# Function tables loaded by hand, and new places for the steps, in the attention of a decoder layer's last stage

### What does this kernel compute?

```python
nx = _rmsnorm(X, g1)                                   # X is layer-normalized x
Q = (nx @ Wq.T).reshape(B, S, H, dk).transpose(0, 2, 1, 3)   # H = 4, dk = 64
Kc = nx @ Wkc.T
Vc = nx @ Wvc.T
scores = jnp.einsum('bhsd,btd->bhst', Q, Kc) * scale
attn = jax.nn.softmax(scores, axis=-1)
out = jnp.einsum('bhst,btd->bhsd', attn, Vc)
X = X + out.transpose(0, 2, 1, 3).reshape(B, S, d) @ Wo.T
nx = _rmsnorm(X, g2)
rw = jax.nn.softmax(nx.reshape(-1, d) @ Wr.T + expert_bias, axis=-1)
topw, topi = jax.lax.top_k(rw, TOP_K)                  # 2 of 8 experts
shared = _swiglu(xf, sW1, sW2, sW3)                    # silu(x W1) * (x W3) W2
...
```

### Which lines change?

The table of places moves out of the function and gets new numbers. A helper `need` loads a function table by hand when another one is loaded: `natural_log_exp_and_others` (which has the logarithm and the exponential) ahead of the logarithm, `exp_and_others` ahead of the hyperbolic tangent. The exponentials of the scores and of the router ask for no table; both sets have that function. The experts' stage loads `exp_and_others` once at its start. The constant of 46 per batch is the same.

```diff
+MOE_TURN = 46.0
+MOE_PLACE = {
+    ("PE", "XT"): (2.989, -2.955),
+    ("PE", "QK"): (5.89, 3.743, 9.467),
+    ("PE", "V"): (7.566,),
+    ("PE", "MX"): (15.91, 20.687, 25.056, 30.46, 32.976, 34.868, 37.532, 44.587),
+    ("PE", "S"): (51.314, 53.931, 64.212, 70.136, 77, 79.736, 81.71, 87.651),
+    ("PE", "AV"): (65.635, 70.101, 63.605, 77.673, 83.356, 74.345, 92.002, 72.724),
+    ("PE", "PU"): (73.716, 80.501, 97.011, 94.22),
+    ("PE", "WO"): (105.561, 97.922),
...
+    ("ACT", "N4"): (-2.804,),
+    ("ACT", "S"): (52.028, 59.573, 67.827, 68.989, 74.403, 77.881, 87.262, 89.461),
+    ("ACT", "NORM"): (82.203, 95.441),
+    ("ACT", "H1"): (142.487, 147.318),
+    ("DVE", "N4"): (1.057,),
+    ("DVE", "MX"): (27.332, 26.771, 32.082, 38.85, 39.468, 41.897, 45.535, 33.71),
...
-    TURN = 46.0
-    PLACE = {
-        ("PE", "XT"): (0, 0.01), ("PE", "QK"): (5.1, 5.11, 7.9), ("PE", "V"): (13.72,),
-        ("PE", "MX"): (14.58, 18.08, 20.72, 29.11, 31.41, 35.32, 37.99, 40.82), ("PE", "NM"): (44.96,),
-        ("PE", "S"): (51.29, 61.8, 65.06, 71.48, 77.1, 78.75, 81.31, 83.77), ("PE", "AV"): (66.29, 70.12, 76.22, 77.54, 82.48, 84.02, 84.57, 88.38),
-        ("PE", "PU"): (75.7, 79.67, 91.39, 93.33), ("PE", "WO"): (107.68, 110.95), ("PE", "FT"): (125.96, 129.51), ("PE", "RT"): (131.78,),
...
-        ("ACT", "N4"): (-1.73,), ("ACT", "QK"): (7.73, 9.93, 13.41), ("ACT", "V"): (13.72,), ("ACT", "NM"): (45.27,),
-        ("ACT", "S"): (60.41, 63.24, 68.15, 73.53, 77.11, 81.3, 83.76, 84.97), ("ACT", "PC"): (78.08,), ("ACT", "NORM"): (84.83, 97.35),
-        ("ACT", "YS"): (91.66, 103.51), ("ACT", "F1"): (116.25,), ("ACT", "F3"): (119.92,), ("ACT", "H1"): (139.86, 149.38),
...
-        ("DVE", "N1"): (-41.2,), ("DVE", "N4"): (-0,), ("DVE", "XT"): (2.76, 3.53), ("DVE", "QK"): (7.89, 9.94, 13.41),
-        ("DVE", "MX"): (14.59, 20.72, 28.45, 31.39, 34.22, 36.5, 39.09, 42.33), ("DVE", "NORM"): (89.36, 100.31), ("DVE", "WO"): (108.57, 116.24),
...
     def scalar_program(eng):
+        loaded = "natural_log_exp_and_others"
+
+        def need(table_set):
+
+            nonlocal loaded
+            if loaded != table_set:
+                eng.preload_act_table_set(table_set)
+                loaded = table_set
+
...
                 after(eng, s_y, 2 * b + pair)
+                need("natural_log_exp_and_others")
                 eng.activation(RS[:, :], pu[:, :], ACT.Ln).then_inc(s_ln, 1)
                 eng.wait_ge(s_ln, 2 * b + pair + 1)
                 eng.activation(RS[:, :], RS[:, :], ACT.Exp, scale=-1.0).then_inc(s_rc, 1)
...
                 after(eng, s_hlo, 2 * b)
+                need("exp_and_others")
                 eng.activation(TH[:, c, :], pb[1 - c][:, :], ACT.Tanh, scale=0.5 / WS).then_inc(s_th, 1)
...
+        eng.preload_act_table_set("exp_and_others")
         rows_out(0)
         for p in range(NP + 2):
```

More of the change, by code:

```diff
@@ L1946, in normal_low @@
                                      in1=self.n16[0][:, t, :], op0=ALU.mult, op1=ALU.subtract).then_inc(self.s_nlo, 1)
+MOE_TURN = 46.0
[4 more added lines that the diff above has]
+    ("PE", "MX"): (15.91, 20.687, 25.056, 30.46, 32.976, 34.868, 37.532, 44.587),
+    ("PE", "NM"): (47.552,),
+    ("PE", "S"): (51.314, 53.931, 64.212, 70.136, 77, 79.736, 81.71, 87.651),
+    ("PE", "AV"): (65.635, 70.101, 63.605, 77.673, 83.356, 74.345, 92.002, 72.724),
+    ("PE", "PU"): (73.716, 80.501, 97.011, 94.22),
+    ("PE", "WO"): (105.561, 97.922),
+    ("PE", "FT"): (121.371, 128.047),
+    ("PE", "RT"): (136.34,),
+    ("PE", "H1"): (140.058, 144.18),
+    ("PE", "H3"): (147.019, 149.392),
+    ("PE", "O"): (163.602, 164.798),
+    ("PE", "RK"): (167.381,),
+    ("ACT", "N4"): (-2.804,),
+    ("ACT", "QK"): (7.446, 2.783, 13.973),
+    ("ACT", "V"): (13.22,),
+    ("ACT", "NM"): (48.557,),
+    ("ACT", "S"): (52.028, 59.573, 67.827, 68.989, 74.403, 77.881, 87.262, 89.461),
+    ("ACT", "PC"): (77.338,),
+    ("ACT", "NORM"): (82.203, 95.441),
+    ("ACT", "YS"): (96.726, 103.393),
+    ("ACT", "F1"): (114.262,),
+    ("ACT", "F3"): (120.082,),
+    ("ACT", "H1"): (142.487, 147.318),
+    ("ACT", "H3"): (155.347, 153.859),
+    ("ACT", "R1"): (147.239,),
+    ("ACT", "R3"): (162.509,),
+    ("ACT", "SPLIT"): (17.321, -14.576),
+    ("DVE", "N1"): (-39.541,),
+    ("DVE", "N4"): (1.057,),
+    ("DVE", "XT"): (2.089, -1.152),
+    ("DVE", "QK"): (8.113, 14.053, 20.312),
+    ("DVE", "MX"): (27.332, 26.771, 32.082, 38.85, 39.468, 41.897, 45.535, 33.71),
+    ("DVE", "NORM"): (93.763, 102.313),
+    ("DVE", "WO"): (114.133, 95.847),
+    ("DVE", "F3"): (130.199,),
+    ("DVE", "FT"): (130.95, 135.751),
+    ("DVE", "RT"): (142.758,),
+    ("DVE", "H1"): (132.951, 152.612),
+    ("DVE", "H3"): (130.649, 139.72),
+    ("DVE", "O"): (172.164, 166.147),
+    ("DVE", "R1"): (151.775,),
+    ("DVE", "R2"): (170.043,),
+    ("DVE", "R3"): (179.404,),
+    ("DVE", "RK"): (173.358,),
+    ("DVE", "SPLIT"): (52.125, 34.791),
+    ("POOL", "NP1"): (-32.33,),
+    ("POOL", "NP2"): (-1.164,),
+    ("POOL", "YS"): (102.953, 105.419),
+    ("POOL", "NP3"): (122.493,),
+    ("POOL", "XR"): (135.768,),
+    ("POOL", "H3"): (160.878, 158.76),
+    ("POOL", "SC"): (183.808, 196.858, 190.891, 197.586),
+    ("POOL", "AD"): (72.671, 77.15, 96.411, 95.249),
+    ("SP", "MR"): (36.513,),
+}
@@ L2079, in group_end @@
         return next((n for n, g in enumerate(groups) if b == g.first + g.count - 1), None)
-    TURN = 46.0
-    PLACE = {
[6 rows of a table removed]
-        ("ACT", "S"): (60.41, 63.24, 68.15, 73.53, 77.11, 81.3, 83.76, 84.97), ("ACT", "PC"): (78.08,), ("ACT", "NORM"): (84.83, 97.35),
-        ("ACT", "YS"): (91.66, 103.51), ("ACT", "F1"): (116.25,), ("ACT", "F3"): (119.92,), ("ACT", "H1"): (139.86, 149.38),
-        ("ACT", "H3"): (153.12, 159.41), ("ACT", "R1"): (151.56,), ("ACT", "R3"): (171.64,), ("ACT", "SPLIT"): (20.41, -8.45),
-        ("DVE", "N1"): (-41.2,), ("DVE", "N4"): (-0,), ("DVE", "XT"): (2.76, 3.53), ("DVE", "QK"): (7.89, 9.94, 13.41),
-        ("DVE", "MX"): (14.59, 20.72, 28.45, 31.39, 34.22, 36.5, 39.09, 42.33), ("DVE", "NORM"): (89.36, 100.31), ("DVE", "WO"): (108.57, 116.24),
[L2098 to L2105, removed]
     GAP = 1.0
@@ L2112, in at @@
         if step == "TB":
-            return b * TURN + PLACE["DVE", "RK"][0] + 0.1 + GAP * i
+            return b * MOE_TURN + MOE_PLACE["DVE", "RK"][0] + 0.1 + GAP * i
         if step in ("TL", "LD"):
-            return (groups[1].first - 1) * TURN + PLACE["DVE", "RK"][0] + GAP * Tables.STEPS + (0.01 if step == "TL" else 1.0)
-        return b * TURN + PLACE[engine, step][i]
+            return (groups[1].first - 1) * MOE_TURN + MOE_PLACE["DVE", "RK"][0] + GAP * Tables.STEPS + (0.01 if step == "TL" else 1.0)
+        return b * MOE_TURN + MOE_PLACE[engine, step][i]
     def at_split(engine, n):
@@ L2121, in at_split @@
         if n < SHARED - ATT:
-            return PLACE["PE", "MX"][0] + 6 * n + (1.3 if engine == "DVE" else 0)
+            return MOE_PLACE["PE", "MX"][0] + 6 * n + (1.3 if engine == "DVE" else 0)
         n -= SHARED - ATT
-        return (n // 2 + 1) * TURN + PLACE[engine, "SPLIT"][n % 2]
+        return (n // 2 + 1) * MOE_TURN + MOE_PLACE[engine, "SPLIT"][n % 2]
     def over(thread, first=0):
```

### What does the profiler show before the change?

How to read it: one execution, slowest core, us unless ns; L and a number is a source line. 1 busy time by engine, 2 the same in 40 slices (tenths; PEclk the granted TensorE clock), 3 DMA queues, 4 the chain that set the end, 5 groups by cost and what they waited for, 6 DMA issues and landing times. The chain is left out here.

```text
span 1903.9 us, 46707 instructions
## 1 busy us (share of the span) xinstructions
PE 1742.9 (92%) x16915; PEld 993.3 (52%) x16915; DVE 1403.2 (74%) x3433; ACT 1177.5 (62%) x2285; POOL 1099.9 (58%) x1102
## 2 busy tenths in 40 slices
PE   6999999999999999987999999987998999799994
PEld 4667666776667676753333333322333434356663
DVE  5877676766667676647788888866799897867677
ACT  2766565655556565536788888883666666445552
POOL 3677665666666566654444443123667776657665
PEclk8999999999999999989999999997999999899997
DMA  6433333222323333143222233201001111234465
GB/s 197 114 69 68 68 68 68 66 56 60 71 64 68 69 79 68 46 86 67 61 58 57 52 67 57 51 11 40 23 24 48 48 51 35 70 87 141 117 214 203
DMA packets 102546, 141.38 MB, mean 74 GB/s; under 512 B 16400, under 2 KB 66352, under 8 KB 102320
## 3 DMA queue, kind: packets, MB, share of 16 engines
q1 hardware_dynamic: 95408, 119.44, 26.4%
q0 software_dynamic: 6912, 18.95, 2.8%
HBM read 53.77 MB, written 33.90 MB: 46 GB/s over the span
## 5 line engine op out<-in xcount | busy, mean ns | idle before, releaser
L827 POOL TENSOR_TENSOR a_P_lo<-a_PR,a_P_hi 128x384 f16<-128x384 f32 (+1 forms) x384 | 379.3, 1003 | 271.0 <-ACT a_PR L636 125.3
L1477 DVE TENSOR_REDUCE x_NM<-x_pm 128x1 f32<-128x512 f32 x512 | 321.4, 683 | 70.6 <-PE x_pm L1214 67.8
L745 DVE CUSTOM_DVE_ANT_0 a_pm<-a_pm,a_causal 128x128 f32<-128x128 f32 (+3 forms) x512 | 243.1, 511 | 134.2 <-PE a_pm L516 130.2
L1397 ACT ACTIVATE x_PR<-x_pS 128x512 f32<-128x512 f32 x512 | 283.6, 595 | 65.5 <-PE x_pS L1230 60.6
L636 ACT ACTIVATE a_PR<-a_pS 128x384 f32<-128x384 f32 (+1 forms) x384 | 202.2, 527 | 150.7 <-PE a_pS L540 146.0
L639 ACT ACTIVATE a_P_hi<-a_pS 128x384 f16<-128x384 f32 (+1 forms) x384 | 203.4, 530 | 26.7 <-PE a_pa L559 26.6
L516 PE MATMUL a_pm<-a_KA,a_QA 128*128 128x128 f16 (+3 forms) x512 | 124.9, 304 | 40.7 <-issue 20.7
L1242 PE MATMUL x_pa<-x_PR,x_V 128*32 128x256 f32 x2048 | 159.6, 394 | 0.1
L538 PE MATMUL a_pS<-a_QA,a_KA 128*128 128x512 f16 (+3 forms) x512 | 152.8, 302 | 2.4 <-ACT a_P_hi L639 1.7
L539 PE MATMUL a_pS<-a_QB,a_KB 128*128 128x512 f16 (+3 forms) x512 | 148.2, 302 | 0.0
L557 PE MATMUL a_pa<-a_V_hi,a_P_hi 128*128 128x65 f16 x1280 | 135.8, 194 | 0.9 <-POOL a_P_lo L827 0.8
(11 more groups left out here) (418 smaller groups left out, 5063.1 us busy)
## 6 DMA issues: line engine op xcount, KB each, us to landing
a_QA<-a_nat_q_hi SPq DMA_DIRECT2D x128, 128.0 KB, 2.3
first_keys<-sent SPq DMA_DIRECT2D x80, 129.0 KB
a_KA<-a_nat_k_hi SPq DMA_DIRECT2D x64, 128.0 KB, 2.3
a_KA<-a_nat_k_lo SPq DMA_DIRECT2D x64, 128.0 KB, 2.4
a_QB<-a_nat_q_lo SPq DMA_DIRECT2D x64, 128.0 KB, 2.3
a_KB<-a_nat_k_hi SPq DMA_DIRECT2D x64, 128.0 KB, 2.3
e_ga<-back SPq DMA_DIRECT2D x16, 512.0 KB, 6.4
first_keys<-in_w SPq DMA_DIRECT2D x12, 512.0 KB, 3.8
```

What stands on the lines that cost most here:

```text
L745: eng.tensor_tensor_reduce(out=pm[i % 2][:, 0:n], in0=pm[i % 2][:, 0:n], in1=causal[:, T - n:T], scale=1.0, scalar=NEG, op0=ALU.add, op1=A ...
L827: eng.tensor_tensor(P16[1][:, m % RH, 0:n], PR[:, m % RF, 0:n], P16[0][:, m % RH, 0:n], ALU.subtract).then_inc(s_el, 1)
L1397: eng.activation(PR[:, kc, j, :], pS[i % 2][:, :], ACT.Exp, scale=SCALE).then_inc(s_e, 1)
L1477: eng.tensor_reduce(NM[:, v % 2, c:c + 1], ring_bank("max", v, n)[:, :], AX.X, ALU.max, negate=True).then_inc(s_red, 1)
```

### How long did it take before?

| what | us |
|---|---|
| time, median of 3 executions (lowest, highest) | 1910.51 (1899.76, 1911.28) |
| span of the profiled execution | 1903.9 |
| PE busy, share of the span | 1742.9 (92%) |
| DVE busy | 1403.2 (74%) |
| ACT busy | 1177.5 (62%) |
| POOL busy | 1099.9 (58%) |

### What was predicted before the run?

The prediction took TensorE to bound the last stage's attention, busy 42.9 to 43.5 of 46 us. It summed -5 - 5 + 1 = -9 against 1910.5, so about 1901 us, 1884 to 1922 in 8 of 10 cases.

### Did it help?

New time over old: 0.9958, so close to no change.

| | before | after |
|---|---|---|
| median of 13 executions, us | 1906.12 | 1896.88 |
| lowest to highest, us | 1899.76 to 1916.44 | 1891.28 to 1904.38 |
| ratio after / before, 95% interval | | 0.9958 (0.9941 to 0.9975) |
| span of the profiled execution, us | 1903.9 | 1902.6 |

The change is worth 0.42% by the ratio (1906.12 x 0.0042 = 8.0 us); the medians differ by 9.2 us. The two profiled executions differ by only 1.3 us (the one after is the slowest of its 13), and that is a matter of the stages ahead, whose code is the same: the first matmul of the changed stage starts at 1285.40 us before and at 1292.65 us after, 7.25 us later. So the traces are read from that matmul on. From it to the first matmul of the experts' stage is "the stage" in what follows: 396.41 us before, 386.75 us after. From there to the end: 222.1 us before, 223.2 after.

What follows compares the result with a forecast made beforehand.

Steps and rivals of the forecast that it cites:

- Two loads a turn are left of four, 20 us of ScalarE less: Last stage's attention: one set for both functions and the new places remove two 1.28 us table loads, 2.6 us a turn.
- The loads can come back where TensorE waits for ScalarE, 5 us: Last stage's attention: TensorE waits 10.5 us ahead of scores, 2.0 ahead of weighted values; 5 us of that counted as gain.
- The prediction's own rule: Last stage's attention: TensorE bounds the turn, so ScalarE's time counts only where TensorE waits for it or what follows it.
- TensorE's wait for the low part of the normalized rows falls by 5 us: Last stage's attention: turning placed at 2.99, producing step at 1.06, both formerly 0; 5 us of the 14.9 us wait saved.
- One more load in the experts' stage, 1 us: Ahead of the experts' stage's work: one extra table load of 1.3 us, entered as +1 in the sum.
- The way to the other side: Last stage's attention: new order upsets TensorE-VectorE balance, each of eight turns stalls 3 us more, 1930 us; slower by over 1%: 0.15.

### Why was the prediction right in its number and not in its reasons?

The forecast was 1901 us, a gain of 9 us against 1910.5 measured by then; the measured ratio is 0.9958, a gain of 8.0 us against 1906.1. The main cause of the gain is the new order of the instructions, and not the tables: with the new places alone, and the compiler's own loads, the ratio to the kernel before was 0.9925 (0.9903 to 0.9947), with the hand-written loads alone and the old places 1.0003 (0.9988 to 1.0019). That the number came out is luck: the forecast added -5 us for loads, -5 for one wait and +1 for one more load, of which the runs show about 0, -1 and +0.6, and the 8 us came from what was not in the sum. "The stage" below is the last stage's attention, from its first matmul to the first of the experts.

**Two loads a turn are left of four, 20 us of ScalarE less. Wrong.** There are 27 loads in the stage before and 27 after, 34.6 us of ScalarE each time. The step that failed was reading the order off the places. The second norm has the place 95.441, which is 3.44 in its turn, ahead of the tangent at 4.49. But within one thread the steps run in sequence, and the norm stands behind the first pair's copy (`YS`) with the place 96.726, so it comes at 4.73, behind that tangent. The order on ScalarE is norm, tangent, norm, tangent, and each needs the other's table. The count before was off as well: 13 of the 16 logarithms had a load ahead of them and 13 one behind, not all 16. The Trainium skill, "ScalarE: Activation LUTs", section "Table sets: the hidden batching unit", asks to batch calls by set and says that a logarithm followed by an exponential needs one load, since one set has both. The trace agrees with the second part (no load stands between them any more, 13 did before), and the first part is what this order did not reach.

**The loads can come back where TensorE waits for ScalarE, 5 us. Wrong, about 0.** With the tangent replaced by a copy and no load left in the stage, ScalarE was 33.5 us lighter than after the change and the stage 1.1 us shorter. The waits of TensorE's weight loads for the exponentials were 12.5 us before and 11.4 after the change. ScalarE has slack here (about 29 of 44 us busy in a turn), so the loads lie in time that it would otherwise wait. The prediction's own rule, that ScalarE's time counts only where TensorE waits for it, stood; the price put on it did not.

**TensorE's wait for the low part of the normalized rows falls by 5 us. Wrong, 1 us.** It was 14.9 us and is 13.9. The new places put TensorE's turning of these rows 1.9 us further behind VectorE's making them (2.99 and 1.06 in place of 0 and 0), but the making takes longer, 5.39 us instead of 4.66 for the four pieces of a batch: the first piece, 0.47 us when nothing holds it, took up to 2.58 us before, beside one of GpSimd's adds, and up to 4.23 after, beside two of them.

**One more load in the experts' stage, 1 us. Of that size.** The load of 1.28 us is on the chain that ended last, and it sets the copy behind it back by 0.6 us (1.26 us behind the stage's first matmul instead of 0.64). From that matmul to the end the traces show 222.1 us before and 223.2 after, but this is not the load alone: four traces without it have 222.1 to 224.0 us, three with it 223.2 to 224.0.

**What brought the 8 us instead.** The stage fell from 396.4 to 386.8 us. The prediction had summed listed waits, and most of the gain does not stand in them: TensorE's busy time fell by 6.35 us with the same matmuls, its idle time by 3.3. Part of this is the granted clock, which was not the same in the two executions; the third of the four steady turns, which ran at 1.00 in both, took 44.3 us before and 42.7 after, and TensorE was busy for 41.2 and 39.8 us of it. By place in the stage, 6.3 us came from the three intervals in which the pipeline of batches fills, 4.4 of them from one turn at 0.96 before and at 1.00 after; 2.3 from the last batch's way out (where TensorE's longest wait for GpSimd's low part of the hidden rows went from 4.22 to 1.93 us); 0.9 from the four steady turns, of which three ran at 1.00 before and one after.

What the new order does on the engines is seen in VectorE's time: 29 us less (325.9 to 296.9) for the same instructions, because fewer of them run beside a GpSimd instruction that holds them up. The low part of the rows ahead of the router took 914 ns a piece before and 560 after. Measured against the shortest instruction of its kind in the traces, VectorE's instructions that ran over by more than 0.15 us did so by 69 us together before and by 38 after, and every one of them ran beside a GpSimd instruction. Of these 31 us, 12 are at GpSimd's adds of exponential tiles (43 to 30) and the rest at its other instructions. With these adds cut short in both orders, the distance of the two fell from 14.1 to 5.4 us of the stage (compiler's loads in both; 13.9 to 6.7 by the medians), so half or a little more of what the order is worth goes with these adds. That the rest goes with GpSimd's other instructions, and that the small stalls inside "busy" on TensorE are waits for VectorE's results, is argued from this, not shown.

**The way to the other side, 3 us more in each of eight turns, 1930 us.** It did not happen: the steady turns took 43.3 to 44.6 us before and 42.7 to 44.3 after. Its sum was loose, too: eight turns of 3 us on 1910.5 make 1934.5.

**What stays open.** The hand-written loads may cost something in the new order: with them the stage took 386.8 us and the ratio was 0.9958 (0.9941 to 0.9975), with the compiler's loads 382.3 us and 0.9925 (0.9903 to 0.9947). The intervals touch, and the two were timed in different jobs. Two differences are seen in the traces. The compiler's loads ahead of the logarithm start without a wait (0.2 us idle ahead of 13) and can run while ScalarE waits for TensorE; the hand-written ones stand behind that wait in the program and start when it is over (21.5 us idle ahead of 27); no kernel with the loads moved ahead of the wait was run. And the four steady turns took 175.5 us with the hand-written loads, one of them at full clock, and 170.4 with the compiler's, all four at full clock; that is more than the 4.5 us by which the stages differ. The last section has the rows.

### What carries over to other kernels?

When places only fix an order, build the merged order (a step comes no earlier than the step ahead of it in its thread) before counting what it saves; here that would have shown four loads a turn at once. Work on an engine with slack is worth what a run without it shows, here 1 us for 34.6 us of table loads. The busy time of an engine is a measure to watch even when it is not the bound: 29 us less VectorE time for the same instructions pointed to where the order gained. And compare stretches of two traces at the same granted clock: the four steady turns seem to gain 0.9 us in all here, and the one of them that ran at 1.00 in both traces gained 1.6 alone.

### What did the runs show of the hardware?

**A VectorE instruction with two inputs in SBUF that starts beside a GpSimd add ends just behind it.** Timelines of one steady turn after the change, VectorE, GpSimd and TensorE, then the spread of these VectorE instructions over the stage (ns: lowest/median/highest), after and before:

```profile
1514.20 5.39 DVE L1945 SCALAR_TENSOR_TENSOR h_n_lo<-first_queries,h_r,h_n_hi 128x256 f16<-128x256 f32 x4
...
1513.46 4.65 POOL L2651 TENSOR_TENSOR f_PR<-f_PR 128x1024 f32<-128x1024 f32 x2
...
1519.65 0.62 PE L83 MATMUL f_pf<-id,h_n_lo 128*128 128x128 f16 x8 [2.87 <-DVE h_n_lo L1945]
...
L1945 DVE SCALAR_TENSOR_TENSOR h_n_lo<-first_queries,h_r,h_n_hi x20: 471/474/4226, 1316.6 to 1561.8; 128x256 f16<-128x256 f32 x20
```

```profile
L1945 DVE SCALAR_TENSOR_TENSOR h_n_lo<-first_queries,h_r,h_n_hi x20: 471/479/2580, 1309.5 to 1562.2; 128x256 f16<-128x256 f32 x20
```

The two adds end at 1518.11 (1513.46 + 4.65). The first of the four pieces takes 4.20 us here and ends at 1518.41, 0.3 us behind them; the others take 0.47 us each. Before the change the first piece stood beside one add and took up to 2580 ns. The same four with the adds cut short, in the kernel with the new places:

```profile
1490.88 1.67 DVE L1945 SCALAR_TENSOR_TENSOR h_n_lo<-first_queries,h_r,h_n_hi 128x256 f16<-128x256 f32 x4
```

5.39 us become 1.67, and TensorE's wait for them is gone. The Trainium skill, "SBUF — State Buffer", section "SBUF: two separate sides", calls the port pair that VectorE and GpSimd share an exclusive lock, held for the whole instruction, which a VectorE instruction with two SBUF inputs needs. The trace agrees: a piece is not slowed in proportion, it is held until both adds are through. In the old order, cutting these adds alone was worth 1.0% (ratio 0.9896), more than the change itself.

**The steady turn's time goes with TensorE's clock.** After the change a turn took 44.3 us at a granted clock of 0.96 and 42.7 at 1.00; in both kinds TensorE had waited about 2.9 us for the low part. With the new places and the compiler's loads it waited less (8.7 us in the stage's six waits instead of 13.9), and the four steady turns were all at 1.00, this being one of them:

```profile
1417.16:1459.86 42.70, 40.35 (x309) 18.20 (x307) 34.86 (x85) 29.11 (x56) 33.31 (x29) 1.00 0.15 51
```

At 1.00 the turn takes 42.7 us with the wait of 2.9 us and 42.6 to 42.7 with that of 1.6: the shorter wait shows in the time only together with the clock. That it is what kept the clock up is not shown; there is one trace of each. In the kernel with the compiler's loads the adds start earlier against the low part, so less of the overlap falls on it:

```profile
1501.88 4.08 DVE L1945 SCALAR_TENSOR_TENSOR h_n_lo<-first_queries,h_r,h_n_hi 128x256 f16<-128x256 f32 x4
...
1499.81 4.67 POOL L2640 TENSOR_TENSOR f_PR<-f_PR 128x1024 f32<-128x1024 f32 x2
```

Here the low part starts 2.07 us into the adds (1501.88 - 1499.81), after the change 0.74 us into them (1514.20 - 1513.46), and it takes 1.31 us less (5.39 - 4.08). The three kernels with the new places bear on what shifted the two against each other. The wait is 8.7 us where the compiler puts a load between logarithm and exponential, 13.9 with the hand-written loads and 13.6 with no load in the stage (the tangent replaced by a copy); the last two have nothing between logarithm and exponential. So the shift goes with that load of 1.28 us and not with the loads ahead of the tangent; by which way it acts was not tested. The two waits, with the compiler's loads and then with none:

```profile
PE f_pf L83 <- DVE h_n_lo L1945: 8.7, 6, 1.7
```

```profile
PE f_pf L83 <- DVE h_n_lo L1945: 13.6, 6, 2.9
```
